# Cross attention's values products merged in pairs, with a new order and without the unread products

## The chip, the cores and the metric

The kernel is written in Bass for one Trainium2 chip and runs on 1 of its cores. A core has a matrix engine (TensorE, PE in the profile; its weight loads are PEld), a vector engine (VectorE, DVE), a scalar engine (ScalarE, ACT), GpSimd (POOL) and a sync engine (SyncE, SP) that issues the DMAs here. The metric is the device time of one execution in microseconds (us), the median of several; lower is better.

## What is computed

The reference is a decoder of two layers over 32 sequences of 128 tokens of width 128, in float32. Each sublayer adds its result to its input, and a layer norm follows. Cut to what matters:

```python
# layer 0
x = layernorm(x + mamba2(x))            # 4 heads of 64, state 128, short convolution, softplus steps
x = layernorm(x + cross0(x, ctx))       # 1 head, masked keys, the context itself as values
x = layernorm(x + expert_choice(x))     # 8 experts, each takes 32 tokens of a sequence, hidden 512, gelu
# layer 1
x = layernorm(x + linear_attn(x))       # 16 heads of 8, elu + 1 features
x = layernorm(x + cross1(x, ctx))       # 16 heads of 8, see below
x = layernorm(x + mixture(x))           # 6 experts, the best 2 of each token, hidden 256, gelu

def cross1(query, ctx):                 # the sublayer that the change is about
    q, k, v = heads(query @ Wq.T + bq), heads(ctx @ Wk.T + bk), heads(ctx @ Wv.T + bv)
    scores = einsum('bhqd,bhkd->bhqk', q, k) / sqrt(8)
    out = einsum('bhqk,bhkd->bhqd', softmax(scores), v)
    return merge(out) @ Wo.T + bo
```

## The kernel before

**Tiles and lanes.** The 32 sequences are cut into 8 tiles of 4 sequences (512 columns). Three lanes hold a tile's buffers each; tile t lies in lane t % 3, and a lane takes its next tile when it is done with one. Each tile goes through the stages m (mamba), c (cross 0), f (expert choice), l (linear attention), x (cross 1) and e (mixture), and after each through a layer norm.

**Steps and turns.** For each engine there is a list of the steps that one tile needs on it, in the order in which that tile takes them (the lists in the `run(pe, "pe", [...])` calls and their like). How the steps of the tiles mix is written down in `TURNS`: a string for each engine, in which each character says which tile's next step comes. Every engine runs its steps strictly in that order; a step that isn't ready holds up all that stands behind it. Steps wait for each other on semaphores: one for each engine, stage and lane that counts finished steps (`at`), and counters for repeated steps (`counted`, `nth`), as x_pv for the values products.

**PSUM.** Each lane has two banks of its own (0 and 1); bank 2 (`bank_heads`) and bank 3 (`bank_mamba`) are shared by all lanes. Cross 1 accumulates its values products in bank 2.

**Cross 1 on the engines.** x_q is the projection of the queries. Query and key parts go through DRAM by DMA and come back stacked (QS, KS). x_max(0) to x_max(7) (PE, line 807) multiply them for the row maxima, which DVE takes (line 951). x_nmt and a DMA put the negative maxima into the stacks. Then, for n = 0 to 7, x_weights(n) (PE, line 833) writes the shifted scores of a pair of blocks into banks 0 and 1, and ACT takes their exponents, x_p(2n) and x_p(2n + 1) (line 1557), into the two buffers of `PTW`, by turns. x_values(0) to x_values(15) (PE, line 847) each multiply one buffer with the values and add into bank 2; four of them make a sequence, and after four of them ACT copies the sums out, x_sum(b) (line 1563). A row sum comes out of the same product, since the values hold a column of ones. x_rows, x_at and x_out follow. In the list of PE's steps x_values(n) stands ahead of x_weights(n + 1).

**Unread products.** The characters m and h in PE's string are no tiles but fillers: a product of 128x128 by 128x512 in bf16 from a constant into bank 3 (m) or bank 2 (h), which nobody reads (line 480). A filler waits for the last reader of its bank (`last_read`). The string has 227 of them, in 89 runs.

**Experts.** In the mixture, e_up (line 903) and e_down (line 918) are PE's products, e_gelu (line 1578) is ACT's activation between them, and e_acc (line 1385) is DVE's weighted sum. ACT loads a table before a function that its current table doesn't hold (ACT_TABLE_LOAD); how often depends on the order of ACT's steps.

**End.** After the last tile's norm (lines 958 to 984, and 1620 on POOL) its rows are stored by DMA.

Of the kernel before, what the change touches and what calls it, by code (L numbers as in the profile page):

```python
# [24 lines left out]
BF16 = mybir.dt.bfloat16  # L25
# [86 lines left out]
           "x_a": 2 * GB, "x_amax": 4 * GB, "x_b": 2 * GB, "x_p": 4 * GB, "x_pv": 4 * GB,  # L112
# [7 lines left out]
        "0mmmmmmm000hh0h00hh0hhh02hh2hhhhhh10001h0000hhhhh0h0hh01101h10hh01110hhhhhhhhhh10101011hhhhh1010h011h012"  # L120
        "2hh2h2hh02h01000200000210001001020121010222010101h01hhhhh0hh0h022h0hh01hhhhhh1hh112h21212101010102102010"
        "201m0112010002000100020001m0000001000m00001010212m210mm010201mmm100mm001000120002000220001210012012mm221"
        "2131mm13323123332312211132111321113111331113111331113311131212133mm3213121123mmmm23113112111323131123211"
        "121113mm113133mmmmmmmm232323233324324244342344323443234222422244222442224422243242232224222234234243mmmm"
        "342mm2324243mmm2324224m242243mmmm22232224mm22242244234mm434344435435355453435544354453533353335533535543"
        "3355335433533544333543335343535mm54mm4m3435335m5mmmmmmmm5m3343343335mm3335333554343434533453454555456456"
        "665465664446444654445466445644466444664446644464545466mm6546454465mm56446445444656464456544454mmm6464664"
        "464656m56667567775677767665756777677775776756757mm767mm566767557565556557675575567m6555m555mmmm755557557"
        "75mm57mm757677765756755767757765655m675755677556757557575657766676665mm666mm556665m666666mmmm66666m7mm76"
        "67mmmm7mm7mm7mm7mm7mmmmm76mm6mmmmmmm7mm77767776mm7776777677mmmm667mmmmmmm77766777mmmm6677767676676667676"  # L130
        "776hh6677677777777777777777"
    ),
    "dve": (
        "00200000002101002000100000001111110111001100101110010000001102102222222120011021210120001101100101110012"
        "22222120000000000000000202211122210011001201201102210222021102002111101100110311311111131333333333223233"
        "33331313311212321233123313122321323333132131331122222144222222222442244442444343444344444443223322432344"
        "24432432344324424442342422234333332553333353355555333535544545555555555444435345533553454353545455355435"
        "35354444434434444334436446446666666666556656666646466445456545664566464556546566646665664444554757555777"
        "77755757775556777677767557755765676677677676767677777767755555666665566676766766567656777576577777555557"
        "776777777777777767666666677677767676676677777777"  # L140
    ),
    "act": (
        "00000002000202101001001110001101110110110010022220001001220001001220010220100210112100002111112122112112"
        "10010020001001000001000100010222200010000101001002000202022032233233323321133211321113211311131131113111"
        "22123333121131131111231331321211211133333143343444344344344322322442224224322242322223224243424422234222"
        "42424243232232222244444254545455455455455443353354333553353333443553334533535354335355353433434333353353"
        "35355553656656654666446464446544566444564464446544454566664544644644446546646545445464646664766767777767"
        "67776677767766677776755755655575775766555655555557577577577575775575775577575755575567676676665665666666"
        "6666665776776777677777666776777677676766676776676777777777677777"
    ),  # L150
    "pool": (
        "00210000000111112011102202100200221122100111120333323333312223221443444343344324432553455455555443544536"
        "466665666545566556477777767766677665777777756767"
    ),
    "sp": (
        "010000000200111111011103122222222213243333333235344444444443655555555457666666666777777777665577"
# [4 lines left out]
def turns(engine, steps, fillers):  # L161

    done = {}
    for turn in TURNS[engine]:
        if turn in fillers:
            yield fillers[turn], None, None
            continue
        tile = int(turn)
        n = done.get(tile, 0)
        done[tile] = n + 1  # L170
        yield steps[n], tile // LANES, tile % LANES


def decoder(nc, x, ctx_r, ctx_t, mask, w, out):
# [6 lines left out]
    with stack:  # L181
# [24 lines left out]
        def run(eng, engine, steps, fillers={}):  # L206

            assert tiles * len(steps) == sum(turn not in fillers for turn in TURNS[engine])
            for step, i, g in turns(engine, steps, fillers):
                step(i, g)  # L210
# [152 lines left out]
        def _(sp):  # L363
# [105 lines left out]
        def _(pe):  # L469
# [3 lines left out]
            dense = wt["shapes"][:, 0:W // 2].bitcast(BF16)  # L473
            last_read = {}
# [39 lines left out]
            def m_xs1(i, g):  # L514
                if ahead(i, g):
                    pe.wait_ge(*at(*ahead(i, g), "m_skip11"))
                last_read[3] = at(i, g, "m_skip11")
# [162 lines left out]
            def f_up(e):  # L680
                def step(i, g):
# [7 lines left out]
                    if choice_bank(i, g, e) == 2:  # L689
                        last_read[2] = counted["f_act"][g], nth(i, g, "f_act", e)  # L690
# [98 lines left out]
            def x_max(n):  # L789
# [3 lines left out]
                def step(i, g):  # L793
                    if n == 0:
# [5 lines left out]
                        last_read[2] = at(i, g, "x_sum3")  # L800
# [106 lines left out]
            def e_down(e):  # L907
# [21 lines left out]
                x_max(3), x_max(4), x_max(5), x_max(6), x_max(7), x_nmt, x_weights(0), x_values(0), x_weights(1), x_values(1), x_values(2), x_weights(2), x_values(3),  # L929
# [837 lines left out]
```

## Time and profile before

| | us |
|---|---|
| median of 3 runs (lowest and highest) | 883.4 (882.95 to 885.54) |
| the profiled execution | 883.24 |
| its span, first to last instruction | 881.5 |
| PE busy | 814.7 (92%) |
| DVE busy | 599.1 (68%) |
| ACT busy | 484.9 (55%) |
| POOL busy | 286.0 (32%) |

The profile is one execution as the hardware profiler recorded it. A matmul in float32 leaves two records, a transpose or a product in bf16 one. A row of a timeline gives the start and the length of a merged stretch of instructions in us, the engine, the line of the kernel, what is written from what, and the count; in brackets stands how long the engine idled just before, and who ended that. Records of matmuls overlap, since they are pipelined: what the engine needs for a step is read from the start of one row to the start of the next. The granted clock (PEclk) is TensorE's, 1.00 for 2.4 GHz and 0.50 for 1.2 GHz.

### The profile page before, as it was taken

What the parts mean: (1) busy time and instruction counts of PE and PEld (TensorE: products, weight loads), DVE (VectorE), ACT (ScalarE), POOL (GpSimd) and SP (SyncE); (2) the same over time, 40 slices, a digit from 0 to 9 for tenths busy, and PEclk for the clock granted to TensorE, in tenths of its full rate; (3) what the DMA queues carried; (4) which work ended last, traced back from release to release, by engine and by line L of the source; (5) the groups of instructions that cost most, each with busy time, mean ns of one, the idle gap of its engine ahead of it and who ended that gap; (6) DMA issues with size and microseconds to landing.
All of it is one profiled execution on the core that took longest, in us unless ns stands there. A gap on an engine that the chain in (4) does not pass through costs nothing. (4 is left out here: it accounts for less than half of the span.)

```text
span 881.5 us, 20821 instructions
## 1 busy us (share of the span) xinstructions
PE 814.7 (92%) x8125; PEld 550.1 (62%) x8125; DVE 599.1 (68%) x1990; ACT 484.9 (55%) x874; POOL 286.0 (32%) x385
## 2 busy tenths in 40 slices
PE   5999989989999999999999999999999999988996
PEld 2446847656666667565865567656775566744565
DVE  4877487576766778677686867667679766646253
ACT  3554733654585545755376455765554546773742
POOL 2352453240424303531155413243315513300010
PEclk9999999999999999999999999999999999999998
DMA  8300033015001220030200320012200320230000
GB/s 312 123 1 13 2 73 84 4 49 119 1 16 37 73 72 3 31 93 19 67 3 14 96 73 1 4 49 72 73 15 1 87 73 1 65 84 2 2 1 36
DMA packets 23741, 42.87 MB, mean 49 GB/s; under 512 B 3150, under 2 KB 17116, under 8 KB 21852
## 3 DMA queue, kind: packets, MB, share of 16 engines
q1 hardware_dynamic: 23644, 41.55, 16.9%
q8 instruction: 64, 1.05, 0.5%
q14 instruction: 33, 0.27, 0.1%
HBM read 26.60 MB, written 14.68 MB: 47 GB/s over the span
## 5 line engine op out<-in xcount | busy, mean ns | idle before, releaser
L1620 POOL TENSOR_TENSOR sm<-sm,neg_half 128x4 f32<-128x4 f32 x56 | 58.6, 1046 | 414.3 <-DVE sm L972 385.0
L1578 ACT ACTIVATE HF<-bank,w_columns 128x512 f32<-128x512 f32 x90 | 61.7, 686 | 81.9 <-PE bank L903 81.7
L903 PE MATMUL bank<-T,w_we 128*128 128x512 f32 x180 | 95.9, 615 | 4.0 <-ACT HF L1578 3.7
L918 PEld LDWEIGHTS bank<-w_we,HF 128*128 128x128 f32 x720 | 85.9, 192 | 17.4 <-issue 16.2
L918 PE MATMUL bank<-w_we,HF 128*128 128x128 f32 x720 | 88.7, 276 | 1.0 <-ACT HF L1578 0.4
L1385 DVE SCALAR_TENSOR_TENSOR R<-bank,sm,R 128x128 f32<-128x128 f32 x180 | 50.5, 342 | 50.2 <-PE bank L918 50.0
L1557 ACT ACTIVATE PT<-bank 128x512 f32<-128x512 f32 x128 | 70.1, 595 | 17.1 <-PE bank L833 14.9
L951 DVE TENSOR_REDUCE sm<-bank 128x4 f32<-128x512 f32 (+1 forms) x104 | 64.9, 646 | 19.5 <-PE bank_heads L807 7.0
L1662 POOL TENSOR_SCALAR PT<-w_shapes,sm 128x128 f32<-128x128 f32 x128 | 51.4, 422 | 76.4 <-DVE sm L1092 67.0
L692 PE MATMUL bank<-A,w_w 128*128 128x128 f32 x480 | 67.9, 284 | 4.6 <-ACT HF L1513 3.3
L1683 POOL TENSOR_SCALAR HF<-w_shapes,sm 128x128 f32<-128x128 f32 x64 | 50.2, 799 | 56.4 <-DVE sm L1221 56.3
L692 PEld LDWEIGHTS bank<-A,w_w 128*128 128x128 f32 x480 | 58.5, 191 | 14.1 <-ACT HF L1513 7.0
L711 PE MATMUL bank<-w_w,HT 128*32 128x128 f32 x1024 | 59.8, 273 | 0.8 <-ACT HF L1513 0.8
L711 PE MATMUL bank<-w_w,HF 128*32 128x128 f32 x1024 | 59.8, 274 | 0.0
L711 PEld LDWEIGHTS bank<-w_w,HT 128*32 128x32 f32 x1024 | 54.5, 110 | 4.8 <-issue 3.3
L847 PE MATMUL bank_heads<-PT,A 128*32 128x128 f32 x1024 | 53.2, 285 | 4.3 <-ACT PT L1557 2.2
L711 PEld LDWEIGHTS bank<-w_w,HF 128*32 128x32 f32 x1024 | 54.4, 110 | 0.0
L1418 ACT ACTIVATE A<-bank 128x512 f32<-128x512 f32 (+1 forms) x40 | 23.9, 597 | 51.9 <-PE bank L488 21.3
L480 PE MATMUL bank_mamba<-w_shapes 128*128 128x512 bf16 x153 | 44.7, 394 | 0.0
L1627 POOL TENSOR_SCALAR X<-R,mv,sm 128x128 f32<-128x128 f32 x48 | 41.7, 868 | 8.5 <-POOL sm L1620 7.3
L847 PEld LDWEIGHTS bank_heads<-PT,A 128*32 128x32 f32 x1024 | 20.8, 108 | 36.5 <-ACT PT L1557 13.9
L958 DVE BATCH_NORM_STATS2 st<-R 128x6 f32<-128x128 f32 x192 | 41.4, 277 | 0.0
(240 smaller groups left out, 1796.0 us busy)
## 6 DMA issues: line engine op xcount, KB each, us to landing
KS<-k_parts SPq DMA_DIRECT2D x16, 384.0 KB
w_w<-in_w_w SPq DMA_DIRECT2D x2, 2048.0 KB, 12.3
k_parts<-PT SPq DMA_DIRECT2D x16, 256.0 KB, 2.4
q_parts<-HT SPq DMA_DIRECT2D x8, 384.0 KB, 2.5
QS<-q_parts SPq DMA_DIRECT2D x16, 192.0 KB
A<-in_x SPq DMA_DIRECT2D x8, 256.0 KB, 3.7
CT<-in_ctxT SPq DMA_DIRECT2D x8, 256.0 KB
A<-in_ctx SPq DMA_DIRECT2D x8, 256.0 KB, 3.1
```

The source lines that it names most:

```text
L692: last = mm(bank[g][choice_bank(i, g, e)][:, f * P:(f + 1) * P], wt["w1"][:, e, f * P:(f + 1) * P], A[6 + e // 4][g][:, e % 4, :], start=T ...
L711: last = mm(bank[g][1][32 * q:32 * q + 32, b * P:(b + 1) * P], hid, wt["w2"][:, 4 * half + q, f, :], start=(f == 0), stop=(f == FT0 - 1), ...
L847: last = mm(bank[g][2][32 * m:32 * m + 32, s * P:(s + 1) * P], VM[g][:, b, 8 * s + 2 * m + j, :], PT[n % 2][g][:, m, :], start=(c == 0), s ...
L903: mm(bank[g][up_bank(i, g, n)][:], wt["we1"][:, e, f * P:(f + 1) * P], flat(T[g]), start=True, stop=True).then_inc(counted["e_up"][g], 1)
L918: last = mm(bank[g][down_bank(i, g, e)][:, b * P:(b + 1) * P], HF[e % 2][g][:, f, b * P:(b + 1) * P], wt["we2"][:, e, f, :], start=(f == 0 ...
L951: return dve.tensor_reduce(out_, in_, AX.X, op, negate=negate)
L1385: last = dve.scalar_tensor_tensor(R[g][:, b, :], bank[g][down_bank(i, g, e)][:, b * P:(b + 1) * P], sm[6][g][:, b * NE1 + e:b * NE1 + e + ...
L1557: act.activation(PTW[g][:, n % 2, :], bank[g][n % 2][:], ACT.Exp).then_inc(counted["x_p"][g], 1)
L1578: act.activation(HFW[g][:, 2 * (e % 2) + f, :], bank[g][up_bank(i, g, n)][:], ACT.Gelu, bias=col["b1"][:, n:n + 1]).then_inc(counted["e_ac ...
L1620: pool.tensor_tensor(sm[6][g][:, first:first + GB], sm[7][g][:, 0:GB], neg_half[:], ALU.pow)\
L1662: last = pool.tensor_scalar(PT[b % 2][g][:, h, :], tri, sm[5][g][:, b * HS + h:b * HS + h + 1], 0.0, ALU.mult, ALU.add)
L1683: last = pool.tensor_scalar(HFW[g][:, h, b * P:(b + 1) * P], tok_row, sm[0][g][:, n:n + 1], sm[0][g][:, 8 + n:9 + n], ALU.is_equal, ALU.mult)
```

## The change

The values products of a pair are one step: x_values(n), n = 0 to 7, waits for both exponents of its pair and makes the 8 products that two steps made before. The exponents have four buffers a lane instead of two: the pairs go by turns into `PTW` and into `HTW`, which held the query parts earlier in the stage. So ACT's x_p(n) waits for the values of two pairs ago instead of the buffer's last reader. In the list of PE's steps x_weights(n + 1) now stands ahead of x_values(n). The fillers are gone, and so is `last_read`. The strings of all five engines are new; from each a line is shown.

```diff
-           ... "x_p": 4 * GB, "x_pv": 4 * GB,
+           ... "x_p": 4 * GB, "x_pv": 2 * GB,
...
 TURNS = {
     "pe": (
-        "0mmmmmmm000hh0h00hh0hhh02hh2hhhhhh10001h0000hhhhh0h0hh01101h10hh01110hhhhhhhhhh10101011hhhhh1010h011h012"
+        "00000000000000000010110110001110202011101000111100100100000000010010012212022012201001012202001210120122"
...
     "dve": (
-        "00200000002101002000100000001111110111001100101110010000001102102222222120011021210120001101100101110012"
+        "00000000000001000001000102110111210010011012010100000011011011100022222102001102220211001200211210111112"
...
     "act": (
-        "00000002000202101001001110001101110110110010022220001001220001001220010220100210112100002111112122112112"
+        "00000000000000001111100001121011202110001011100000000000011012202012201202212201201210101202111112211212112"
...
     "pool": (
-        "00210000000111112011102202100200221122100111120333323333312223221443444443344324432553455455555443544536"
+        "00000010002111021101110000222210012221112011120333332322333122233144443443444233343254555554445535444536"
...
     "sp": (
-        "010000000200111111011103122222222213243333333235344444444443655555555457666666666777777777665577"
+        "010000000002111111110013122222222221433333333325443444444436555555545476656666666777777777665577"
...
+        def weights(g, n):
+            return (PTW, HTW)[n % 4 // 2][g][:, n % 2, :]
...
-                sp.wait_ge(counted["x_pv"][g], nth(i, g, "x_pv", 4 * GB - 1))
+                sp.wait_ge(counted["x_pv"][g], nth(i, g, "x_pv", 2 * GB - 1))
                 load_x(i + 1, g)
...
-            def filler(k):
-                def step(i, g):
-                    if k in last_read:
-                        pe.wait_ge(*last_read[k])
-                    mm(bank[0][k][:], dense[:, 0:P], dense, start=True, stop=True)
-                return step
...
             def x_values(n):
-                b, c = n // 4, n % 4
-                s, j = c // 2, c % 2
+                b, s = n // 2, n % 2
                 def step(i, g):
-                    if c == 0 and b:
+                    if s == 0 and b:
                         pe.wait_ge(*at(i, g, f"x_sum{b - 1}"))
-                    pe.wait_ge(counted["x_p"][g], nth(i, g, "x_p", n))
-                    for m in range(4):
-                        last = mm(bank[g][2][32 * m:32 * m + 32, s * P:(s + 1) * P], VM[g][:, b, 8 * s + 2 * m + j, :],
-                                  PT[n % 2][g][:, m, :], start=(c == 0), stop=(c == 3), skip_group_check=True)
+                    pe.wait_ge(counted["x_p"][g], nth(i, g, "x_p", 2 * n + 1))
+                    for j in range(2):
+                        for m in range(4):
+                            last = mm(bank[g][2][32 * m:32 * m + 32, s * P:(s + 1) * P],
+                                      VM[g][:, b, 8 * s + 2 * m + j, :], weights(g, 2 * n + j)[:, m * P:(m + 1) * P],
+                                      start=(s == 0 and j == 0), stop=(s == 1 and j == 1), skip_group_check=True)
                     last.then_inc(counted["x_pv"][g], 1)
...
-                ..., x_nmt, x_weights(0), x_values(0), x_weights(1), x_values(1), x_values(2), x_weights(2), x_values(3),
+                ..., x_nmt, x_weights(0), x_weights(1), x_values(0), x_weights(2), x_values(1),
...
-            ], {"m": filler(3), "h": filler(2)})
+            ])
...
             def x_p(n):
...
-                    if n >= 2:
-                        act.wait_ge(counted["x_pv"][g], nth(i, g, "x_pv", n - 2))
-                    act.activation(PTW[g][:, n % 2, :], bank[g][n % 2][:], ACT.Exp).then_inc(counted["x_p"][g], 1)
+                    if n >= 4:
+                        act.wait_ge(counted["x_pv"][g], nth(i, g, "x_pv", n // 2 - 2))
+                    act.activation(weights(g, n), bank[g][n % 2][:], ACT.Exp).then_inc(counted["x_p"][g], 1)
```

How the instructions stand on PE, at three places. In these rows a name such as `bank` stands for the lane's banks, x4 or x8 counts products, and line numbers of the new kernel are lower by 12 to 16.

The first tile's weights and values in cross 1, before: rows of line 833 are x_weights, those of line 847 x_values, the others are other tiles' steps.

```order
L833 MATMUL bank<-QS,KS 128x128 x8
L723 MATMUL bank<-A_1,HF 128x128 x8
L847 MATMUL bank_heads<-PT,A_0 32x128 x4
L833 MATMUL bank<-QS,KS 128x128 x8
L847 MATMUL bank_heads<-PT,A_0 32x128 x4
L624 MATMUL bank<-A_2 128x128 x4
L847 MATMUL bank_heads<-PT,A_0 32x128 x4
```

The same place now: line 817 is x_weights, line 831 x_values.

```order
L817 MATMUL bank<-QS,KS 128x128 x8
L831 MATMUL bank_heads<-PT,A_0 32x128 x8
L708 MATMUL bank<-A_1,HF 128x128 x8
L817 MATMUL bank<-QS,KS 128x128 x8
L831 MATMUL bank_heads<-HT,A_0 32x128 x8
L481 MATMUL bank<-CT,w_wk 128x512
L476 MATMUL bank<-w_shapes,A_2 128x128 x4
L817 MATMUL bank<-QS,KS 128x128 x8
```

The values come in eights, from PT and HT by turns, and each pair's weights stand ahead of the values of the pair before.

The start, on PE, before: tile 0's stage m, with fillers (line 480) between its steps, and a transpose and a projection of tile 2 (from R, and to bank at line 493).

```order
L537 MATMUL bank<-A_0,T 128x128 x4
L480 MATMUL bank_heads<-w_shapes 128x512 x2
L493 MATMUL bank_mamba<-T,w_inT 128x512
L480 MATMUL bank_heads<-w_shapes 128x512 x3
L488 MATMUL bank<-w_shapes,A_0 128x128 x8
L488 MATMUL bank<-w_shapes,R 128x128 x4
L480 MATMUL bank_heads<-w_shapes 128x512 x2
L493 MATMUL bank<-T,w_inT 128x512
L480 MATMUL bank_heads<-w_shapes 128x512 x6
```

And now:

```order
L524 MATMUL bank<-A_0,T 128x128 x4
L481 MATMUL bank_mamba<-T,w_inT 128x512
L476 MATMUL bank<-w_shapes,A_0 128x128 x8
L481 MATMUL bank_mamba<-T,w_inT 128x512
L550 MATMUL bank<-PT,w_shapes 128x512 x2
L563 MATMUL bank_mamba<-HT,A_0 64x128 x4
```

The fillers and the other tiles' steps are gone from between tile 0's.

The last tile's weights and values, before: line 903 is an e_up and line 886 a transpose of tile 6's gates, line 631 its bias product.

```order
L833 MATMUL bank<-QS,KS 128x128 x8
L480 MATMUL bank_mamba<-w_shapes 128x512 x4
L903 MATMUL bank<-T,w_we 128x512
L886 MATMUL bank<-w_shapes,sm_0 6x128 x4
L847 MATMUL bank_heads<-PT,A_1 32x128 x4
L480 MATMUL bank_mamba<-w_shapes 128x512 x7
L847 MATMUL bank_heads<-PT,A_1 32x128 x4
L833 MATMUL bank<-QS,KS 128x128 x8
L847 MATMUL bank_heads<-PT,A_1 32x128 x4
L631 MATMUL bank<-w_b,HT 128x128 x4
```

And now, where line 903 is e_down of tiles 5 and 6, and line 842 x_rows of tile 7:

```order
L831 MATMUL bank_heads<-PT,A_1 32x128 x8
L903 MATMUL bank<-w_we,HF 128x128 x16
L817 MATMUL bank<-QS,KS 128x128 x8
L831 MATMUL bank_heads<-HT,A_1 32x128 x8
L817 MATMUL bank<-QS,KS 128x128 x8
L831 MATMUL bank_heads<-PT,A_1 32x128 x8
```

After the row of 16 products every row up to the end of the program is tile 7's.

## Rows read from the trace of the kernel before

**Rows 1.** The page: busy times; the granted clock in 40 slices; the chain by engine.

```profile
PE 814.7 (92%) x8125; PEld 550.1 (62%) x8125; DVE 599.1 (68%) x1990; ACT 484.9 (55%) x874; POOL 286.0 (32%) x385
...
PEclk9999999999999999999999999999999999999998
...
PE 29%; DVE 8%; ACT 5%; issue 2%; POOL 1%; POOLq 0%; DVEq 0%; ACTq 0%
```

**Rows 2.** Line 480 alone in stretches: length; PE busy (count); PEld busy; clock; DMA.

```profile
0.00:80.00 80.00, 17.54 (x58) 6.06 (x58) 1.00 0.35 124
...
780.00:881.50 101.50, 14.95 (x55) 4.32 (x55) 0.98 0.04 12
sum 881.50, PE 65.63 PEld 21.19; mean PE 16.41 PEld 5.30
```

**Rows 3.** PE's timeline at tile 6's and tile 7's values, and line 847 on the page.

```profile
783.66 0.42 PE L847 MATMUL bank_heads<-PT,A 128*32 128x128 f32 x8 [0.41 <-ACT A L1563]
784.02 0.40 PE L833 MATMUL bank<-QS,KS 50*128 50x128 bf16 x8
...
828.70 0.65 PE L847 MATMUL bank_heads<-PT,A 128*32 128x128 f32 x16
829.27 0.66 PE L857 MATMUL bank<-w_shapes,A 128*128 128x128 f32 x4
...
L847 PE MATMUL bank_heads<-PT,A 128*32 128x128 f32 x1024 | 53.2, 285 | 4.3 <-ACT PT L1557 2.2
```

**Rows 4.** ACT's timeline from 780.95 on, at tile 6's exponents.

```profile
780.95 1.28 ACT L1557 ACT_TABLE_LOAD   x1
782.24 1.08 ACT L1557 ACTIVATE PT<-bank 128x512 f32<-128x512 f32 x2
...
784.46 1.09 ACT L1557 ACTIVATE PT<-bank 128x512 f32<-128x512 f32 x2 [0.85 <-PE bank L833]
786.03 1.09 ACT L1557 ACTIVATE PT<-bank 128x512 f32<-128x512 f32 x2 [0.49 <-PE bank L833]
```

**Rows 5.** PE's timeline at two runs of unread products.

```profile
189.68 0.59 PE L480 MATMUL bank_mamba<-w_shapes 128*128 128x512 bf16 x2
190.62 0.43 PE L498 MATMUL bank<-T,w_wg 128*32 128x128 f32 x8 [0.35 <-ACT T L1418]
...
825.09 1.04 PE L480 MATMUL bank_mamba<-w_shapes 128*128 128x512 bf16 x4
825.96 1.02 PE L903 MATMUL bank<-T,w_we 128*128 128x512 f32 x2
```

**Rows 6.** PE's timeline: tile 7's first x_max, its e_b2 and an e_up and e_down.

```profile
790.40 0.21 PE L807 MATMUL bank<-KS,QS 48*128 48x128 bf16 x1 [0.27 <-ACT A L1563]
...
853.46 1.15 PE L631 MATMUL bank<-w_b,HT 6*128 6x128 f32 x8
...
855.50 1.02 PE L903 MATMUL bank_mamba<-T,w_we 128*128 128x512 f32 x2
856.36 1.95 PE L918 MATMUL bank_heads<-w_we,HF 128*128 128x128 f32 x16
858.15 1.02 PE L903 MATMUL bank<-T,w_we 128*128 128x512 f32 x2
```

**Rows 7.** PE around 702.7: two stretches (PE busy, clock, DMA), and its timeline.

```profile
699.30:702.70 3.40, 2.17 (x35) 1.00 0.04 7
702.70:706.10 3.40, 3.40 (x24) 0.50 0.00 0
...
702.57 0.32 PE L655 MATMUL bank<-w_shapes,sm 128*32 128x128 f32 x1 [0.96 <-DVE sm L1179]
...
703.11 1.91 PE L493 MATMUL bank<-T,w_wq 128*128 128x512 f32 x2
704.95 0.66 PE L847 MATMUL bank_heads<-PT,A 128*32 128x128 f32 x8
705.54 0.61 PE L833 MATMUL bank<-QS,KS 50*128 50x128 bf16 x8
```

More of the change, by code:

```diff
@@ L125 @@
[L125 to L129, printed above, removed]
@@ new lines @@
+        "21212312332333243444342344432324422324222324222444242224432423244343342324223342423322324242422422223242"
+        "34324432323424343444354555435455453543533455343355335533355335335343453545443433534453534433435353533533"
+        "33435343534553453455455546546656456665456644556446644666446446464464445464646564546446565444456464654544"
+        "64544456546464644646656665767776765777665767775677576767776765676757656767576565557757575555555575575677"
+        "56675767677765767657677677655666676676666775566676766557676557757655656655566566767676756667576766756766"
@@ L132 @@
+        "576677567777777777777777777777777777777777777777"
     ),
     "dve": (
[L134 to L137 removed]
@@ new lines @@
+        "33333311321122123213312232331221333133313232123222222231221121422242444444444433344444424244432232334324"
+        "42334344233244244442434333244333333233223332535355555555555545445555553354334434543553445455344355355553"
+        "54544354544344343364464444464666666666666556656666446444566645456654656455646665666455664444475755577777"
+        "77555775767767556777557677667655655756776677766777777775757666665666655666666667775577777665776677657566"
+        "677775776775677777767776565566567777777777777777"
@@ L148 @@
-        "67776677767766677776755755655575775766555655555557577577577575775575775577575755575567676676665665666666"
-        "6666665776776777677777666776777677676766676776676777777777677777"
+        "00000000000000001111100001121011202110001011100000000000011012202012201202212201210101202111112211212112"
+        "00100100010020001001000100021022002010000101001000200202022032233233233231313211322111331131123111311111"
+        "12313233211132113112213213313111113113333143344344344342424422322232244222223342242224232344434224232242"
@@ L150 @@
+        "23324324424222224224444254454555455453535533433345553343353335334333345354554335343353344354355353333335"
+        "35555365655656666566445664545644466446444644444445464665654464564444646465464445455644646664766767776776"
+        "77776677767667667777677556655675757557555555555555775777577757775667766666766766756665676666565576577657"
+        "5665566566656666656656776777777757767777777777777777777777777777"
     ),
     "pool": (
-        "00210000000111112011102202100200221122100111120333323333312223221443444343344324432553455455555443544536"
@@ L153, with turns @@
-        "466665666545566556477777767766677665777777756767"
+        "00000010002111021101110000222210012221112011120333332322333122233144443443444233343254555554445535444536"
+        "566666566455665556477777766677676757767777656777"
     ),
     "sp": (
-        "010000000200111111011103122222222213243333333235344444444443655555555457666666666777777777665577"
+        "010000000002111111110013122222222221433333333325443444444436555555545476656666666777777777665577"
     ),
 }
-def turns(engine, steps, fillers):
+def turns(engine, steps):
@@ L163, in turns @@
     done = {}
[L164 to L168, printed above, removed]
+    for tile in map(int, TURNS[engine]):
         n = done.get(tile, 0)
@@ L204, in sig, with run @@
             return sequence[q][g]
-        def run(eng, engine, steps, fillers={}):
-            assert tiles * len(steps) == sum(turn not in fillers for turn in TURNS[engine])
-            for step, i, g in turns(engine, steps, fillers):
+        def run(eng, engine, steps):
+            assert tiles * len(steps) == len(TURNS[engine])
+            for step, i, g in turns(engine, steps):
                 step(i, g)
@@ L928, in _ @@
                 l_rows, l_q, l_ctx(0), l_ctx(1), l_num, l_at, l_out, x_v, x_xt, x_q, x_max(0), x_max(1), x_max(2),
-                x_max(3), x_max(4), x_max(5), x_max(6), x_max(7), x_nmt, x_weights(0), x_values(0), x_weights(1), x_values(1), x_values(2), x_weights(2), x_values(3),
-                x_values(4), x_weights(3), x_values(5), x_values(6), x_weights(4), x_values(7),
-                x_values(8), x_weights(5), x_values(9), x_values(10), x_weights(6), x_values(11),
-                x_values(12), x_weights(7), x_values(13), x_values(14), x_values(15),
+                x_max(3), x_max(4), x_max(5), x_max(6), x_max(7), x_nmt, x_weights(0), x_weights(1), x_values(0), x_weights(2), x_values(1),
+                x_weights(3), x_values(2), x_weights(4), x_values(3), x_weights(5), x_values(4),
+                x_weights(6), x_values(5), x_weights(7), x_values(6), x_values(7),
                 x_rows(0), x_rows(1), x_at, x_out, e_xt, e_gt, e_gate_rows, e_up(0), e_up(1), e_ct,
@@ L1561, in step @@
                 def step(i, g):
-                    act.wait_ge(counted["x_pv"][g], nth(i, g, "x_pv", 4 * b + 3))
+                    act.wait_ge(counted["x_pv"][g], nth(i, g, "x_pv", 2 * b + 1))
                     act.activation(SUMS[g][:, 2 * b * P:2 * (b + 1) * P], bank[g][2][:, 0:2 * P], ACT.Copy)\
```

24 lines of the change are left out of this document (4 added, 20 removed).

## The prediction

> **What bounds the kernel now.** I read the page's busy times first, then four stretches, then the groups by line, and last the timeline of single places. TensorE is busy for 814.7 of 881.5 us, the next engine, VectorE, for 599.1 [rows 1]. So the kernel is bound by PE and by what PE waits for. But 227 of PE's products are unread (line 480); they fill 65.6 us of its busy time, 17.5 of it in the first 80 us and 15.0 in the last 101 [rows 2]. They stand where PE would otherwise wait, so about 750 us is work that counts, and some 130 us of the span is waiting that the page doesn't show as idle. The chain that ended last puts only 29% of the span on PE, 8% on DVE and 5% on ACT [rows 1]: PE is handed from one short wait to the next, and no single wait is large. What is to be seen in [rows 1] besides is the granted clock: 9 in all slices but the last.
>
> **The sum's base.** The profiled execution took 883.24 us, of which 881.5 are the span. It is within 0.2 us of the median, 883.4, so what I add or take away goes on 883.2.
>
> **Merged values.** Before, a step of x_values is 8 records and PE's next work starts 0.35 us after it (783.66 to 784.02: 0.36) [rows 3]. Where two steps stand together, 16 records take 0.57 (828.70 to 829.27) [rows 3]. A merged pair so costs 0.57 instead of 0.70. In the order PE has 115 groups of values before and 64 after: 51 x 0.13 = 6.6 us less PE work. PE is the path in part only; between 0 and -7 I take **-5**, near the full amount, because PE is 92% busy.
>
> **Four buffers, weights ahead of values.** From 782 on, where little else is there for PE, ACT's pairs of exponents start at 782.24, 784.46 and 786.03: 2.2 and 1.6 us in turn [rows 4]. The long ones are those where x_values waits for x_sum, with x_weights queued behind it (ACT idle 0.85 instead of 0.49). In the new order x_weights(n+1) stands ahead of x_values(n), so every pair can go at 0.49 + 1.09 = 1.58. The price: the first half of the values now waits for the second exponent too. What is queued behind it is other tiles' work, but the x_weights ahead of it waits for the same exponent, so nothing is held longer. Half of 8 x 8 pairs x 0.64 would be 20 us if nothing covered it; but PE's idle time just before the values is 4.3 us in all [rows 3], since other tiles' products cover the rest. Between 0 and -5 I take **-2**. The buffers 2 and 3 lie in HT, where the query parts and the shift lay; x_weights(0) waited for their DMAs already, so no wait is new there. On SP, load_next waits for the same moment as before, the last values.
>
> **ACT's tables.** In the order ACT has 72 table loads before, 61 after. One takes 1.28 us [rows 4]: 11 x 1.28 = 14.1 us less on ACT. ACT is 55% busy and 5% of the chain, so most of this is covered by PE's other work; but the loads stand straight ahead of exponents and activations for which PE waits (780.95 [rows 4]). Between 0 and -14 I take **-3**. The Trainium skill (ScalarE: Activation LUTs, What ACT_TABLE_LOAD costs) adds a drain of 1.38 us to each switch, 2.66 in all, by which ACT would lose 29 us; the trace doesn't agree, the exponent after the load at 780.95 starts at 782.24, 1.29 us later [rows 4].
>
> **Unread products gone.** Most of them end before the next real product can start: after the two at 189.68 PE still idles 0.35 us [rows 5]. In 8 of the 89 runs the next product follows with no gap, as at 825.09, where four cost 0.87 us [rows 5]. These 8 runs hold 26 products, at 0.216 each 5.6 us at most. Some of it is wait in any case: **-2**, between 0 and -6.
>
> **The order.** I counted in both orders the places where PE goes from one step of a tile straight to the next of the same tile that first needs another engine's answer: 48 before, 37 after. Such a place costs about 0.9 us (between e_xt and e_gt PE has no real work from 189.68 to 190.62 [rows 5]), so 11 x 0.9 = 10 us could go. Against it: in tile 0's stage m nothing of tiles 1 and 2 stands between, and f_spread of tiles 0 and 1 follows its f_prob_t closer than before. I take **-4**, between -10 and +10, since a replanned order can lose as easily on DVE's and ACT's queues.
>
> **The end.** Before, from tile 7's x_max(0) at 790.40 to the end are 91.1 us, with tile 6's experts between [rows 6]. Now tile 7's maxima stand among the experts of tiles 5 and 6, and from its x_weights(2) on tile 7 is alone. The first part: 11 e_up x 0.86 (855.50 to 856.36), 9 e_down x 1.79 (856.36 to 858.15), 8 x_max at 0.40 (as long as x_weights at 784.02) and 1.7 for its transposes, two weights and one values are 30.5 us of PE, with some 4 us of waits 34 [rows 3, 6]. The second, along the chain: 6 pairs x 1.58 = 9.5 and 0.9 for the last values; from there to e_b2 24.2 us before (829.27 to 853.46), with 8 e_up and 5 e_down of tile 6 between, 15.8 us of work, of which I take half as standing in waits that tile 7 has anyway: 24.2 - 7.9 = 16.3; from e_b2 to the end 28.0 as before (853.46 to 881.5) [rows 3, 6]. Sum 54.7, with the first part 89: **-2**, between -8 and +8 for the waits I can't see.
>
> **The clock.** Between 702.7 and 706.1 the granted clock was 0.50, the level of 1.2 GHz [rows 7]. Just before, PE had been busy 2.17 of 3.40 us, with 0.96 us of waiting at the end [rows 7]. In the slow stretch x_q took 1.84 us from start to start against 0.86 for an e_up of the same shape at full clock, the values 0.59 against 0.36, the weights 0.61 against 0.40: 1.4 us more PE work [rows 3, 6, 7]. I put 0.9 of that on the path, as PE waits for ACT soon after. How often will that happen without the unread products? 20 of the 89 runs hold four to ten of them (111 of 227 products): there PE did next to nothing else for 0.9 us and more. By the order most of these runs stand in the first tiles' stages and among tile 7's maxima and values, and [rows 2] has 58 of the products in the first 80 us and 55 in the last 101. The new order fills tile 7's maxima better but has a thin stretch of its own, the lone tile 7. I take 12 such stretches: 12 x 0.9 = **+11**, between 0 and 20 x 1.7 = 34 (half of 3.4 lost each time).
>
> **Sum.** -5 - 2 - 3 - 2 - 4 - 2 + 11 = -7: **876 us**, chance 0.40, with 869 to 882 as its own range.
>
> **Rivals.**
> 1. *The clock takes it all back* (slower). The gains are 18 us, so it decides from 20 slow stretches at 0.9 us, or 13 at 1.4. For it: the runs stand at just those places, and a slow PE lengthens the chain of a lone tile directly. Against it: after a slow stretch PE's products last longer, and the row of before shows full clock again after 706.1 (the page's row has 9 everywhere but at the end [rows 1]). With 20 at 1.25 it is 883.2 - 18 + 25 = **890 us**. Chance 0.30.
> 2. *The clock hardly falls.* Then +11 is about 1: **866 us**. For it: one fall only in 881 us, although PE often waits. The Trainium skill (TensorE: Matmul & The Clock Gate, Why this matters for your kernels) lets the clock fall after long idle gaps between bursts; the new kernel has hardly any after the start, so by this rule it would stay high and the time would be this one. The trace speaks against it: the fall at 702.7 came with no idle gap over 0.96 us [rows 7]. Chance 0.17.
> 3. *The lone tile eats the gain.* If the end costs +5 instead of -2, because every e_gelu and e_acc of tile 7 is now bare, and the order gives nothing, it is 876 + 7 + 4 = 887, less 4 if ACT's loads there go too: **883 us**, no change. For it: before, PE had 53 us of work in the last 72, now 32 in 55 (estimates from the steps' lengths in [rows 3, 6]). Chance 0.13.
>
> **How the numbers follow.** The measurement can tell 0.3%, 2.6 us. Faster: 0.36 of the forecast's 0.40 and rival 2's 0.17 = 0.53. Within: 0.04 + 0.03 of rival 1 + 0.10 of rival 3 = 0.17. Slower: 0.27 + 0.03 = 0.30. The range 862 to 893 leaves out some 0.04 below and 0.13 above.
>
> **What the profile after would show.** Values: 64 groups of 16 records of about 0.57 us. ACT: 61 table loads, some 14 us less. PE busy near 760 us (814.7 - 65.6 - 6.6 + 12 x 1.4). The clock row: about 12 stretches at 0.50, a mean near 0.98; more than 20 means rival 1, fewer than 4 rival 2. The end: tile 7's x_max(0) 89 us before the last instruction; 95 means rival 3. The forecast is wrong if DVE's share of the chain grows well over 8%: then the order itself has lost, which I could not price from rows.

## The result and the profile after

The changed kernel takes 896.8 us (median of 4 runs, 895.31 to 898.40) against 884.1 beside it: a ratio of 1.0149, 95% interval 1.0135 to 1.0163. It is slower by 13 us, where 876 was forecast, and it lies above the range (862 to 893) too. The profiled execution took 898.40 us, its span is 896.5.

Three rows of the page after, to be held against [rows 1]: busy times, granted clock in 40 slices, chain by engine.

```profile
PE 785.6 (88%) x7898; PEld 552.2 (62%) x7898; DVE 603.0 (67%) x1990; ACT 468.2 (52%) x863; POOL 286.3 (32%) x385
...
PEclk9798997999999999999999999999999889999769
...
PE 36%; DVE 9%; ACT 7%; issue 2%; POOL 1%; POOLq 0%; DVEq 0%; ACTq 0%
```

PE has 227 products fewer, and forecast were about 760 us of busy time; it shows 785.6. A reason is in the clock row: where [rows 1] has 9 up to the last slice, the row of after has dips in three places, the first 150 us, around 711 to 725, and the end. The records of the clock give 9 stretches at 0.50, 78.5 us in all (the last 6 us, after PE's last product, are left out here and below); before there was one of 3.4.

Windows over some of these stretches: length; busy time (count) of PE, PEld, DVE, ACT and POOL; clock; DMA.

```profile
21.80:32.10 10.30, 6.99 (x14) 2.89 (x12) 6.38 (x24) 5.14 (x8) 4.55 (x13) 0.50 0.66 248
137.90:148.10 10.20, 6.51 (x34) 5.26 (x34) 7.32 (x22) 1.47 (x2) 0.00 (x0) 0.50 0.39 90
711.30:725.00 13.70, 13.17 (x138) 9.22 (x138) 7.97 (x31) 5.58 (x12) 0.00 (x0) 0.50 0.25 61
841.00:864.90 23.90, 17.31 (x127) 9.67 (x128) 7.91 (x34) 8.26 (x17) 4.00 (x4) 0.50 0.06 23
```

The third row matters most: PE is busy 96% of those 13.7 us, and the clock is low all the same. And PE's timeline of after at tile 7's last pairs, where the clock falls at 841.0 (columns as in [rows 3]; line 817 is x_weights, 831 x_values):

```profile
836.28 0.40 PE L817 MATMUL bank<-QS,KS 50*128 50x128 bf16 x8
836.61 0.64 PE L831 MATMUL bank_heads<-HT,A 128*32 128x128 f32 x16
837.86 0.40 PE L817 MATMUL bank<-QS,KS 50*128 50x128 bf16 x8 [0.61 <-ACT PT L1541]
...
841.30 0.61 PE L817 MATMUL bank<-QS,KS 50*128 50x128 bf16 x8 [0.89 <-ACT PT L1541]
841.95 1.08 PE L831 MATMUL bank_heads<-PT,A 128*32 128x128 f32 x16
843.09 0.61 PE L817 MATMUL bank<-QS,KS 50*128 50x128 bf16 x8
```

Up to there the pairs come every 1.58 us (836.28 to 837.86), as forecast, with PE waiting 0.61 for ACT. At the low clock weights and values take 0.61 and 1.08 instead of 0.40 and 0.64; PE has next to no wait left, and a pair takes 1.79 (841.30 to 843.09). So the forecast's mechanism is there, and so is rival 1's clock. How much is the clock, and where is the gain that was to stand against it?

### The profile page after: what moved, and what is told of

Same layout as the page of the kernel before. It is cut to its first block, busy times and chain, and to the rows that moved or that the text cites. A ratio compares the mean times of both kernels' runs of the same rounds, so it can differ in the third digit from the quotient of the medians.

```text
span 896.5 us, 20340 instructions
## 1 busy us (share of the span) xinstructions
PE 785.6 (88%) x7898; PEld 552.2 (62%) x7898; DVE 603.0 (67%) x1990; ACT 468.2 (52%) x863; POOL 286.3 (32%) x385
## 4 chain that ended last, share of the span: by engine, by line
PE 36%; DVE 9%; ACT 7%; issue 2%; POOL 1%; POOLq 0%; DVEq 0%; ACTq 0%
PE bank L888 6%; PE bank L903 6%; PE bank L677 3%; PE bank L696 3%; PE bank L476 2%; PE bank L618 2%; PE bank L481 2%; ACT HF L1562 1%; PE bank_heads L831 1%; ACT L1562 1%; PE bank L663 1%; PE bank L817 1%; DVE st L942 1%; PE bank L550 1%; DVE R L1369 1%
## 5 line engine op out<-in xcount | busy, mean ns | idle before, releaser
L888 PE MATMUL bank<-T,w_we 128*128 128x512 f32 x180 | 99.5, 637 | 12.8 <-ACT HF L1562 12.8
L1431 ACT ACTIVATE X<-R,sm 128x128 f32<-128x128 f32 x48 | 23.6, 492 | 45.8 <-DVE sm L965 45.6
L888 PEld LDWEIGHTS bank<-T,w_we 128*128 128x128 f32 x180 | 27.8, 194 | 28.0 <-ACT HF L1562 23.9
L1541 ACT ACTIVATE PT<-bank 128x512 f32<-128x512 f32 x64 | 35.2, 596 | 8.3 <-PE bank L817 8.1
L1541 ACT ACTIVATE HT<-bank 128x512 f32<-128x512 f32 x64 | 34.9, 597 | 4.0 <-PE bank L817 3.8
```

The lines of the kernel that those rows point to most:

```text
L888: mm(bank[g][up_bank(i, g, n)][:], wt["we1"][:, e, f * P:(f + 1) * P], flat(T[g]), start=True, stop=True).then_inc(counted["e_up"][g], 1)
L1541: act.activation(weights(g, n), bank[g][n % 2][:], ACT.Exp).then_inc(counted["x_p"][g], 1)
```

## The experiments

**Theory A**: the clock. The parts of the change gain, and the low clock that came with the loss of the unread products takes more than that back. **Theory B**: the order. The new order itself loses, and the clock is a small part. Four kernels cross the two: old order or new, with or without unread products, values merged in all but the first.

**old_no_unread**: the kernel before, with m and h deleted from PE's string; nothing else.

```diff
-        "0mmmmmmm000hh0h00hh0hhh02hh2hhhhhh10001h0000hhhhh0h0hh01101h10hh01110hhhhh...
+        "0000000002210001000000011011001110101010111010011012222020100020000021...
```

> The kernel before with its 227 unread products taken out of PE's list and nothing else. Theory A (the clock): the changed kernel lost because 23 lengths of 3.41 us at clock 0.50 came with the loss of the unread products, and hid some 18 us of gain. Then this kernel gets such stretches too, where the long runs stood (the first 100 us, the stretch around 700 to 800, the end): 10 to 25 lengths, and it is slower by 10 to 25 us, 893 to 908. Theory B (the order): the new order itself is what lost, the clock is a small part; then taking the products out of the old order costs little, 880 to 888, with at most a few slow stretches on the path.

Measured: 900.9 us, ratio 1.0205 (1.0177 to 1.0233), 17 us slower, with 64.9 us at 0.50 in the profiled execution. Theory A.

**old_merged**: the changed kernel's code, with the strings of before; m and h stay, and in PE's string every second x_values turn of a tile is dropped.

```diff
-                ..., x_nmt, x_weights(0), x_values(0), x_weights(1), x_values(1), x_values(2), x_weights(2), x_values(3),
+                ..., x_nmt, x_weights(0), x_weights(1), x_values(0), x_weights(2), x_values(1),
```

> The kernel before with its order and its unread products, but with the values in pairs, the four exponent buffers and the weights ahead of the values (every second values step is dropped from PE's string). Theories A and B: both hold the prediction's two terms, -5 for the merge and -2 for the buffers, so 877 (872 to 883), clock near 1. Theory C (the merge or the buffers themselves lose, since the first half of the values now waits for both exponents): 884 to 895.

Measured: 880.4, ratio 0.9953 (0.9937 to 0.9970); 3.4 us at 0.50. The merge and the buffers together gain 3.6 us, half of the 7 forecast. Theory C falls.

**old_merged_no_unread**: the same without m and h.

> As the run with the old order and merged values, without the unread products. It differs from the changed kernel in the order of the five engines alone. Theory A: 10 to 25 slow lengths and 890 to 903, near the changed kernel's 896.8. Theory B: 874 to 882, some 15 to 20 us faster than the changed kernel, which then has the order to blame.

Measured: 898.7, ratio 1.0150 (1.0119 to 1.0182); 75.1 us at 0.50. Its time is the changed kernel's to 2 us, though it has the old order: the new order isn't to blame.

**new_unread**: the changed kernel, with unread products put into PE's waits. Besides banks 2 and 3 (h, m) they use a bank of lane 2 where that lane is idle, at the start and at the end (s).

```diff
-        "0000000000000000001011011000111020201110100011110010010000000001001001...
+        "0ssss000sss0ss00sss0ssss0sssssssssssss000ss0000sss0ss0101101sss1s0sss0...
```

> The changed kernel with 338 unread products put back where its own trace has PE waiting 0.45 us or more, as many as fit in the wait (0.216 us each), in whatever bank is free there. Theory A: the clock stays near 1 and the hidden gain shows, 866 to 876. Theory B: the clock stays near 1 and the time hardly falls, 888 to 897. Where products overrun their wait some us may be lost in either case.

Measured: 881.0 (8 runs), ratio 0.9971 (0.9958 to 0.9985); nothing at 0.50. The page's rows:

```profile
PE 827.7 (94%) x8188; PEld 563.8 (64%) x8236; DVE 603.5 (69%) x1990; ACT 468.2 (53%) x863; POOL 286.4 (33%) x385
...
PEclk9999999999999999999999999999999999999999
```

It is 15.8 us faster than the changed kernel with 42 us more busy time on PE. That settles the larger half of Theory A. The time goes with the clock where the code stays the same, too: of the ten executions of one kernel below (old_head_new_rest) the five with a mean granted clock of 0.998 took 877.8 to 878.9 us, and the four with 0.987 to 0.991 took 882.8 to 884.2. But the time of new_unread is not 866 to 876: at full clock the whole change is worth only 2.9 us. The hidden gain of 18 isn't there.

**Where the clock costs.** Two kernels keep part of those products: new_unread_head the 133 of the first 165 us, new_unread_tail the 82 from 690 us on.

> The changed kernel with unread products only in the waits of its first 165 us (133 of the 338). Theory A1 (each slow stretch puts its delay on the end, and delays add): the head's slow stretches (30.7 of 78.5 slow us in the changed kernel) go, those after 690 stay; at 160 to 700 us the full set ran 7.4 us ahead of the changed kernel at every step, so 896.8 - 7.4 = 889 (887 to 891). Theory A2 (a delay in the head is absorbed later, where engines wait anyway): 894 to 897.

> The changed kernel with unread products only in the waits after 690 us (82). Theory A1: the slow stretches of the first 160 us stay with their 7.4 us, those of 711 to 868 go: 896.8 - 8.4 = 888 (886 to 891). Theory A2: the end alone decides, 881 to 884.

Measured: 887.9 (ratio 1.0049, 1.0026 to 1.0072) and 893.1 (1.0111, 1.0093 to 1.0129). The first is as A1 says, though its ten executions spread from 884.8 to 894.2. The second is 5 us above: its profiled execution (891.0) has a stretch of 10.2 us at 0.50 from 608.5 on, where the changed kernel's, with the same instructions there, has none; by tile 4's last e_down below it is 3.8 us behind the changed kernel. Starts of PE's last e_down of a tile, in us, from the traces:

| tile | after | new_unread_head | new_unread | new_unread_tail |
|---|---|---|---|---|
| 0 | 238.2 | 231.0 | 230.8 | 238.6 |
| 2 | 442.1 | 435.0 | 434.7 | 442.6 |
| 4 | 643.3 | 636.2 | 635.9 | 647.1 |
| 6 | 834.4 | 825.2 | 820.9 | 832.2 |
| 7 | 887.2 | 877.7 | 868.6 | 879.9 |

The 7 us that the head costs (after against new_unread_head: 7.2 at tile 0, 7.1 at tile 4) are carried unchanged through 400 us: a delay at the start isn't absorbed. The end, where new_unread_head has no unread products, costs 9.1 more (877.7 against 868.6 at tile 7).

**Which waits matter.** The prediction counted slow stretches from the 20 runs of four and more unread products. Two kernels of the old order with merged values keep only those, or only the others.

> The old order with merged values, keeping only the unread products that stand in runs of four or more: 111 of 227, in 20 of 89 runs. Theory K1 (the long waits are what the clock falls on, as the prediction's count of stretches assumed): few slow stretches, 880 to 884, as with all of them (880.4). Theory K2 (short waits count alike, each product by its length): about half of the 18 us between 880.4 and 898.7, 887 to 892.

> The counterpart: only the 116 unread products in the 69 runs of one to three are kept. K1: 894 to 900, as with none (898.7). K2: 887 to 892.

Measured: 887.9 (1.0040, 1.0025 to 1.0056) and 889.4 (1.0067, 1.0051 to 1.0082), with 30.7 and 37.5 us at 0.50. K2: the 111 products in long runs and the 116 in short ones are worth about the same. The clock was held by all of them, not by the long runs alone.

The price of the low clock comes from kernels that differ in unread products alone (profiled executions):

| kernel | us | us at 0.50 |
|---|---|---|
| new_unread | 879.7 | 0 |
| new_unread_head | 888.8 | 41.0 |
| new_unread_tail | 891.0 | 41.0 |
| after | 898.4 | 78.5 |
| old_merged | 880.9 | 3.4 |
| old_merged_long_runs | 889.4 | 30.7 |
| old_merged_short_runs | 888.1 | 37.5 |
| old_merged_no_unread | 899.0 | 75.1 |
| before | 883.2 | 3.4 |
| old_no_unread | 897.7 | 64.9 |

From all to none it is 18.7 / 78.5 = 0.24 us for each us at 0.50 in the new order, 18.1 / 71.7 = 0.25 in the old one with merged values, 14.5 / 61.5 = 0.24 before; the partial ones, each against the kernel with all of them, lie between 0.21 and 0.31. Between executions of one kernel the price is some 0.3 (an estimate from the mean clocks and times of 8 executions of new_unread and 10 each of new_unread_head and old_head_new_rest). The Trainium skill (TensorE: Matmul & The Clock Gate, HAM oscillation — how this bites in real kernels) takes half of the throttled time as the penalty, by which an estimate for 78.5 us would be 39; the runs show half of that. PE was waiting for other engines in part of the slow time (busy for 17.31 of the 23.90 us from 841.0 on), which may be why.

**Is four buffers a small term?** new_two_buffers is new_unread with two buffers.

```diff
-            return (PTW, HTW)[n % 4 // 2][g][:, n % 2, :]
+            return PTW[g][:, n % 2, :]
...
-                    if n >= 4:
-                        act.wait_ge(counted["x_pv"][g], nth(i, g, "x_pv", n // 2 - 2))
+                    if n >= 2:
+                        act.wait_ge(counted["x_pv"][g], nth(i, g, "x_pv", n // 2 - 1))
```

> The changed kernel with all 338 unread products and two exponent buffers a lane instead of four: an exponent waits for the values of the pair before. Theory P (the prediction's term, four buffers are worth about 2 us of 8 x 8 pairs): 881 + 2 = 883 (881 to 886). Rival Q (with pairs merged the two buffers stop ACT for a whole values step each time and what is behind it on ACT's queue waits too): 0.3 us and more for each of 56 pairs, 898 and up.

Measured: 923.5, ratio 1.0451 (1.0434 to 1.0468), 42 us above new_unread. Rival Q. The group of ACT's exponents in new_two_buffers (busy, mean ns, then idle time before and its releaser), and the two groups of new_unread:

```profile
L1563 ACT ACTIVATE PT<-bank 128x512 f32<-128x512 f32 x128 | 70.1, 594 | 57.3 <-PE bank_heads L851 57.1
```

```profile
L1563 ACT ACTIVATE PT<-bank 128x512 f32<-128x512 f32 x64 | 35.2, 595 | 7.7 <-PE bank L837 7.5
L1563 ACT ACTIVATE HT<-bank 128x512 f32<-128x512 f32 x64 | 34.9, 597 | 3.7 <-PE bank L837 3.6
```

ACT's idle time before exponents is 57.3 us instead of 11.4, and who ends it has changed: the values (line 851), no longer the weights (837). PE's timeline shows why (line 925 is e_down of other tiles):

```profile
855.87 0.40 PE L837 MATMUL bank<-QS,KS 50*128 50x128 bf16 x8
856.19 0.65 PE L851 MATMUL bank_heads<-PT,A 128*32 128x128 f32 x16
856.77 3.84 PE L925 MATMUL bank<-w_we,HF 128*128 128x128 f32 x32
860.54 0.40 PE L837 MATMUL bank<-QS,KS 50*128 50x128 bf16 x8
860.87 0.64 PE L851 MATMUL bank_heads<-PT,A 128*32 128x128 f32 x16
...
862.78 0.40 PE L837 MATMUL bank<-QS,KS 50*128 50x128 bf16 x8 [0.73 <-ACT PT L1563]
```

With two buffers the exponents of the next pair can't start before the values at 860.87 have freed theirs, though their scores, written from 860.54 on, are ready before that; and behind the waiting exponent stands the rest of ACT's queue. A pair takes 2.24 us here (860.54 to 862.78), against the 1.58 seen above with four buffers; 0.66 more for each of the 64 pairs, if nothing covered it, would be 42 us. Not all of the 42 need be this wait: the profiled execution also has 30.7 us at 0.50, where new_unread has none, which at 0.24 would be some 7 us (both are estimates). So the extra buffers aren't a term beside the merge but its condition in this order.

**ACT's tables.** new_more_loads is new_unread with one small exponential in each tile's e_gelu(6).

```diff
+                    if n == 6:
+                        act.activation(scratch[:], col["b1"][:, n:n + 1], ACT.Exp)
                     act.activation(HFW[g][:, 2 * (e % 2) + f, :], bank[g][up_bank(i, g, n)][:], ACT.Gelu,
```

> The changed kernel with all 338 unread products, and in each tile's e_gelu(6) one exponential of 128 numbers ahead of the activation, so that ACT loads two tables more in most tiles, up to 16 loads of 1.28 us in all. The prediction put -3 on 11 loads fewer, 0.27 each: then 881 + 4.4 = 885. Rival H (the loads are hidden behind PE's other work): 881 to 882. Rival F (each is on the path in full): 898 to 902.

Measured: 891.8, ratio 1.0096 (1.0080 to 1.0111): 10.8 us for 16 loads (77 instead of 61). The new ones, eight at line 1586 and eight more than the 17 of after at line 1587:

```profile
L1587 ACT ACT_TABLE_LOAD x25 | 32.1, 1283 | 0.3
...
L1586 ACT ACT_TABLE_LOAD x8 | 10.3, 1283 | 3.5 <-PE bank L926 3.4
```

That is 0.67 us a load at this place (with the small exponential), half of its length and over twice the 0.27 that the prediction took. The clock has no part in it (nothing at 0.50). H and F both fall, and so does the prediction's 885.

**Where the order's gain went.** At some points both orders have done exactly the same steps on PE. The time of PE's next step there, in us:

| point | old_merged | new_unread | old_merged_no_unread | after |
|---|---|---|---|---|
| tile 1 about to f_up(1), tile 0 after x_q | 137.5 | 142.5 | 145.3 | 149.9 |
| tile 2 after e_up(6), tile 4 after f_prob_t | 413.3 | 416.2 | 420.7 | 423.5 |
| tile 4 after e_down(4), tile 6 after f_up(0) | 634.5 | 634.4 | 645.6 | 641.8 |
| tile 5 after x_rows(0), tile 7 after f_gather | 713.2 | 713.8 | 726.4 | 724.6 |
| tile 7 after e_up(11) | 868.0 | 866.8 | 886.0 | 885.5 |

In both pairs of columns the new order is some 5 us behind after 140 us, makes that up by 640, and ends within 1.2 us of the old one. The loss shows at tile 1's f_spread (line 648 after, 661 before). PE's timeline of after, first at the same step of tile 0, and of before ahead of tile 1's step:

```profile
72.90 1.21 PE L648 MATMUL bank<-HT,ones_row 32*128 32x512 bf16 x2 [2.51 <-DVE HT L1189]
...
133.59 1.12 PE L550 MATMUL bank<-PT,w_shapes 128*128 128x512 f32 x2
140.47 1.20 PE L648 MATMUL bank<-HT,ones_row 32*128 32x512 bf16 x2 [5.75 <-DVE HT L1189]
```

```profile
128.62 1.12 PE L493 MATMUL bank<-T,w_wq 128*128 128x512 f32 x2 [0.26 <-ACT T L1418]
129.68 0.60 PE L661 MATMUL bank<-HT,ones_row 32*128 32x512 bf16 x2
```

Before there is no wait at tile 1's. After, PE stands still for 5.75 us, and DVE's timeline just ahead of that, from which four rows stand here, has hardly a gap:

```profile
132.77 0.69 DVE L1104 TENSOR_TENSOR HT<-HF 128x512 f32<-128x512 f32 x1 [0.15 <-ACT HF L1471]
...
134.68 0.67 DVE L1281 TENSOR_TENSOR A<-A,HT 128x512 f32<-128x512 f32 x1
...
139.54 0.16 DVE L1186 CAST PT<-topi 32x32 f32<-32x32 uint32 x1
139.73 1.28 DVE L1189 TENSOR_TENSOR HT<-PT,w_shapes 32x512 bf16<-32x512 f32 x2
```

DVE sorts out tile 1's tokens (f_top, four rounds) with tile 2's m_mix (132.77) just ahead and tile 0's query parts (from 134.68) in between, and f_spread is next in PE's order. In new_unread the wait is there too, filled with 25 unread products. **old_head_new_rest** takes the old order up to the end of tile 0 and the new one from there.

> A splice: the orders of all engines from the kernel before (with merged values and its unread products) up to the point where tile 0 is done (about 230 us), from there those of the changed kernel with unread products. Both orders have the same steps done at that point. Theory O1 (the new order gains in the middle and at the end what it loses in the head, where tiles 1 and 2 lag: at tile 0's last e_down it was 3.2 us later than the old order): 3 us below the run with the new order and all unread products, 877 to 879, the fastest so far. Theory O2 (the two orders are alike everywhere, and the splice only breaks up both): 880 to 884.

Measured: 879.7 (10 runs, 877.8 to 884.2), ratio 0.9965 (0.9945 to 0.9984). Its profiled execution is 3.3 us ahead of new_unread at tile 0's last e_down (227.5 against 230.8), 1.5 at tile 1's (331.9 against 333.4), and 1.4 at the end. So the loss of the head is real, but most of it comes back before tile 1 is done. O1 and O2 can't be told apart by the medians, 879.7 and 881.0. At a like clock the splice is ahead by some 1.5 us: its five executions at 0.998 took 877.8 to 878.9, the three of new_unread at 0.998 and 0.999 took 879.7 to 880.0. That is O1's direction and half of its size.

**splice_refilled** is the same splice with unread products in every wait.

> The splice (old head, new rest) with its unread products set anew from its own trace: 410 instead of 267, in every wait of 0.42 us or more. Its executions lay at 878 or at 881 to 884. Theory A: the upper ones are those in which a slow stretch came where a wait was left open; with the waits filled all lie near 878 (876 to 879). Rival: the spread has another cause, or products overrun their waits; 880 to 884 as before.

Measured: 879.9 (5 runs, 879.0 to 880.4), ratio 0.9955 (0.9941 to 0.9968). The spread is gone, as theory A wants, but the level is not 878. What the 143 added products cost in its place isn't shown. The three best kernels (old_merged, the two splices) lie within 0.7 us of each other, 0.4% faster than before.

## Why the prediction was wrong

The sum said 883.2 - 18 + 11. At full clock the change brought 879.7 in the profiled execution, which is -3.6 instead of -18, and the clock +18.7 instead of +11. Two steps failed. The larger is the gains: the two for the merge and the buffers (-7) brought 3.6 in old_merged, and those for ACT's tables, the order and the end (-9) brought nothing clear (881.0 in new_unread against 880.4 in old_merged; 1.2 us less in the profiled executions); the last -2, for products that are gone, can't show where they are put back. The other is the clock's count: 12 short stretches, where the runs showed fewer and longer ones of twice the length in all. Point by point:

- **The clock.** The mechanism was right, and the price too: 0.9 us for 3.4 at 0.50 is 0.26 per us; measured 0.24. The count failed. I took 12 stretches of 3.4, 41 us, and got 9 of 3.4 to 23.9, 78.5 us. Two things were missed. The count came from the long runs alone, and the short ones turned out to be worth as much. And I let the clock recover after 3.4 us each time, because it did so after 706.1 [rows 7]; in after it stayed low for 13.7 us with PE busy 13.17 of them, and for 23.9 at the end. Rival 1, with 20 stretches and 25 us, was the right one on this side; its 25 us were more than the 18.7 measured, and it kept the gains at 18, so that its 890 is 7 us short.
- **Merged values.** The pair takes 0.57 as forecast: in the timeline of after below, 0.58 from the values to the next step. But with the four buffers it brought 3.6 us, not 7. "Near the full amount, because PE is 92% busy" was wrong by this kernel's own numbers: of the 815 us of busy time 65.6 were unread products, so PE was waiting in a seventh of the span, and work taken away there may only make a wait longer (this reading was not tried by itself).

```profile
770.39 0.64 PE L831 MATMUL bank_heads<-HT,A 128*32 128x128 f32 x16
770.97 0.40 PE L817 MATMUL bank<-QS,KS 50*128 50x128 bf16 x8
```

- **Four buffers.** Priced as ACT's shorter turns, -2. The turn of 1.58 us came as forecast. The run with two buffers shows +42: the price of not having them once the values are merged is of another kind, a wait of ACT's queue in every pair.
- **ACT's tables.** All 61 loads came as read from the order. -0.27 each was too little rather than too much, if the place that was measured (0.67) is like the 11 that went. What the 11 were worth in the new order wasn't tried; it lies inside the difference of the two orders, which is near zero.
- **The order.** -4 was taken from counting places where one tile's steps follow each other, 48 to 37, at 0.9 each. The count says nothing of how long a wait is: one wait of 5.75 us behind DVE weighs as much as six such places. The text named what could undo the forecast, f_spread of tiles 0 and 1 closer to its f_prob_t, and put no price on it: it is there that PE waits 2.51 and 5.75 us for DVE. For a sign it looked at DVE's share of the chain (9% after, 8% before), where this doesn't show.
- **Unread products' overrun.** -2 for products that delay the next step. No run shows it apart from the clock; with 338 of them set back the kernel gains 15.8 in all.
- **The end.** This step held. At full clock tile 7 needs 32.3 us from x_max(0) to x_weights(2) and 55.2 from there to the end (790.43, 822.75 and 877.9 in new_unread), where 34 and 54.7 were worked out: 87.5 against 91.1 before [rows 6]. In after the same parts take 33.9 and 60.2; the second holds the 23.9 us at 0.50. Rival 3's lone tile costs nothing of its own. But the end starts later in the new order: tile 7's x_max(0) stands at 788.27 in old_merged, whose span is 879.1, so that of 3.3 us gained at the end 1.2 are left.
- **Rival 2.** The change as made refutes it: 78.5 us at 0.50. With the unread products put back its clock came about, and not its 866, since it had the same 18 us of gain in it. The rule of the Trainium skill (TensorE: Matmul & The Clock Gate, Why this matters for your kernels) that the clock falls after long idle gaps tells one of the nine falls at most: the one at 137.9 stands in the wait of 5.75 us, but between 685.5 and the fall at 711.3 no wait on PE was longer than 0.86 us.

```profile
708.49 0.43 PE L486 MATMUL bank<-T,w_gate 128*32 128x128 f32 x8 [0.78 <-ACT T L1402]
...
711.13 0.28 PE L642 MATMUL bank<-w_shapes,sm 128*32 128x128 f32 x1 [0.86 <-DVE sm L1163]
```

Both errors made the forecast too low: 14 us of gains that weren't there, 8 us of clock.

## What to carry to other kernels

Work that nobody reads can be load-bearing: before it is taken out, price it alone, on the kernel as it is, and price the rest of the change with it left in. Three changes made together (merge, order, no unread products) gave +13; the first alone gives -3.6, the order nothing clear, and the last costs 17. Here the gains on an engine that is busy but not the whole path came to half or less; an order is better judged by its longest waits, not by the number of its tight places.

## What the runs showed of the hardware

- The granted clock can stay at 0.50 through 13.7 us in which PE is busy 96% of the time; PE then ran x_weights and x_values in turn, with waits of 0.18 us for ACT, then f_spread, some transposes and one f_gather.
- It can fall without a long pause: PE's last waits before the fall at 711.3 were 0.78 and 0.86 us. Of the nine falls one, at 137.9, came in a wait of 5.75 us, and one, at 73.0, right after a wait of 2.51. In the same kernel 563 us, from 148.1 to 711.3, went by at full clock without any unread product, with waits of up to 1.21 us.
- A us at 0.50 costs 0.24 or 0.25 us of the end, in three forms of the kernel alike, and some 0.3 between executions of one kernel; and where unread products are left out, the stretches fall in other places from one execution to the next (608.5 in new_unread_tail), which widens the spread of the times (877.8 to 884.2 in old_head_new_rest, 879.0 to 880.4 with all waits filled).
